# Second buffers for the softmax rows, shorter class rows, and other places and times for the gate and three weights

## The diff under test

There are two PL and two PC buffers in place of one each, used by turns, with semaphores of their own, so a softmax waits for the scatters of the softmax two before it. The waits for the two scatters stand apart, each before the weights that need it. The rows of PC have a pitch of 112 elements a head (1824 with the margin) in place of 128 (2080), in the scatter, the read back, the transposes and their copy. The gate of the first group of tokens goes where class scores stood, the two bias rows where V was staged. The wg pieces are issued in slots 0 to 7 (before: 4 to 11), the four wbig pieces one a slot in slots 21 to 24 (before: all in slot 15), the eight wo pieces one a slot in slots 23 to 30 (before: all in slot 23).

```diff
 PROW = H * 128 + 32
+
+CROW = H * WK + 32
 NEG = -30000.0
...
     dint("plimg", [TOK * PROW])
-    dint("pcimg", [TOK * PROW])
+    dint("pcimg", [TOK * CROW])
     dint("wbimg", [128 * 8192])
...
     d_gl, d_gc, d_gp = sems("d_gl", 2), sems("d_gc", 2), sems("d_gp", 2)
-    d_scl, d_scc = sem("d_scl"), sem("d_scc")
+    d_scl, d_scc = sems("d_scl", 2), sems("d_scc", 2)
     d_pc, d_vc, d_pl, d_vl = sems("d_pc", 2), sems("d_vc", 4), sems("d_pl", 6), sems("d_vl", 6)
...
     QS = [rw1[:, 4480 + i * 704:4480 + (i + 1) * 704] for i in range(2)]
-    PL, PC = rw1[:, 5888:5888 + PROW + 1], rt[:, 0:PROW + 1]
+
+    PL = [rw1[:, 5888:5888 + PROW], ry[:, WB:WB + PROW]]
+    PC = [rt[:, 0:CROW], ry[:, WB + PROW:WB + PROW + CROW]]
     TB = [rx[:, i * 704:(i + 1) * 704] for i in range(2)]
...
     wbig, wo_ = rw2, rq
-    gslot = {3: 4, 4: 3, 5: 0, 6: 1}
+
+    gate_home = {3: (rs, 0), 4: (ry, 3 * 4096), 5: (ry, 0), 6: (ry, 4096)}
     rqf = rq.bitcast(F32)
...
 
-    obr, fbr, sel = rs[0:2, 0:1024], rs[0:2, 1024:2048], rs[0:2, 2048:2176]
+    obr, fbr, sel = rv[0:2, 0:1024], rv[0:2, 1024:2048], rs[0:2, 3 * ROW - 128:3 * ROW]
     ofb, ohi, olo = rw1.bitcast(F32)[:, 0:16], rw1[:, 64:80], rw1[:, 80:96]
...
         def scatter(v):
+            s = v % 2
             e.wait_ge(v_p, 2 * v + 1)
...
                 e.dma_start(out=bass.AP(t["plimg"], (2 * v + k) * PROW, [[32 * PROW, 64], [1, PROW]]),
-                            in_=PL[k * 64:(k + 1) * 64, 0:PROW]).then_inc(d_scl, 16)
+                            in_=PL[s][k * 64:(k + 1) * 64, :]).then_inc(d_scl[s], 16)
             e.wait_ge(v_p, 2 * v + 2)
-            e.dma_start(out=bass.AP(t["pcimg"], v * 128 * PROW, [[PROW, 128], [1, PROW]]), in_=PC[:, 0:PROW]).then_inc(d_scc, 16)
+            e.dma_start(out=bass.AP(t["pcimg"], v * 128 * CROW, [[CROW, 128], [1, CROW]]), in_=PC[s]).then_inc(d_scc[s], 16)
 
...
                 e.wait_ge(p_tr, u - 1)
-            e.wait_ge(d_scc, 16 * (u + 1))
+            e.wait_ge(d_scc[u % 2], 16 * (u // 2 + 1))
             for k in range(2):
-                e.dma_start(out=sv(rk, RP[u % 2], [1, 2048], p0=k * 64, np_=64),
-                            in_=bass.AP(t["pcimg"], (u * 128 + k * 64) * PROW, [[PROW - 1, 64], [1, 2048]])).then_inc(d_pc[u % 2], 16)
+                e.dma_start(out=sv(rk, RP[u % 2], [1, H * WK], p0=k * 64, np_=64),
+                            in_=bass.AP(t["pcimg"], (u * 128 + k * 64) * CROW, [[CROW - 1, 64], [1, H * WK]])).then_inc(d_pc[u % 2], 16)
 
...
                 scatter(v)
-            if s == 17:
-                for q in range(3):
-                    e.wait_ge(d_c[q], 16 * ((NU - q + 2) // 3))
+            if s == 19:
+                for q in range(2):
+                    e.wait_ge(d_v[q], 16 * 14)
                 e.wait_ge(d_bw, 16)
...
                     e.dma_start(out=dst, in_=bass.AP(t["bimg"], k * D, [[2 * D, 2], [1, D]])).then_inc(d_br, 16)
-        e.wait_ge(d_scl, 32 * NU)
         for q in range(2):
-            e.wait_ge(d_v[q], 16 * 14)
+            e.wait_ge(d_scl[q], 32 * (NU // 2))
         for tt in range(3):
...
             for h in range(H):
-                tp = e.transpose(ph[:, b * 1024 + h * 128:b * 1024 + (h + 1) * 128],
-                                 sv(rk, RP[w % 2] + h * 128, [1, 128]), ident[:])
+                tp = e.transpose(ph[0:WK, b * 1024 + h * 128:b * 1024 + (h + 1) * 128],
+                                 sv(rk, RP[w % 2] + h * WK, [1, WK]), ident[:])
             tp.then_inc(p_tr, 1)
...
 
-            def weights(out, j0, slot0, *dims):
-
-                return e.tensor_tensor(sv(out.tensor, out.offset + j0, [128, 16], *([a, n] for a, _, n in dims)),
+            def weights(out, head, j0, slot0, *dims):
+
+                return e.tensor_tensor(sv(out.tensor, out.offset + j0, [head, 16], *([a, n] for a, _, n in dims)),
                                        sv(rx, T.offset + slot0 * 16, [1, 16], *([16 * b, n] for _, b, n in dims)),
...
             if v == 0:
-                e.wait_ge(g_zero, 2)
-            else:
-                e.wait_ge(d_scl, 32 * v)
-                e.wait_ge(d_scc, 16 * v)
-            weights(PL, 0, 33, (1, 1, 1))
-            weights(PL, 16, 0, (1, 1, 33)).then_inc(v_p, 1)
-            weights(PC, 40, 34, (2, 1, 4))
-            weights(PC, 0, 38, (16, 1, 3))
-            weights(PC, 36, 41, (9, 1, 2))
-            weights(PC, 24, 43, (1, 1, 1)).then_inc(v_p, 1)
+                e.wait_ge(g_zero, 3)
+            elif v >= 2:
+                e.wait_ge(d_scl[s], 32 * (v // 2))
+            weights(PL[s], 128, 0, 33, (1, 1, 1))
+            weights(PL[s], 128, 16, 0, (1, 1, 33)).then_inc(v_p, 1)
+            if v >= 2:
+                e.wait_ge(d_scc[s], 16 * (v // 2))
+            weights(PC[s], WK, 40, 34, (2, 1, 4))
+            weights(PC[s], WK, 0, 38, (16, 1, 3))
+            weights(PC[s], WK, 36, 41, (9, 1, 2))
+            weights(PC[s], WK, 24, 43, (1, 1, 1)).then_inc(v_p, 1)
 
...
                     e.wait_ge(p_op, s - 1)
+                gate, place = gate_home[3 + s // 4]
                 e.tensor_tensor(GA[s % 2].rearrange("p (a n) -> p a n", a=8), sv(ps, (4 - 2 * (s % 2)) * 512, [128, 8], [1, 128]),
-                                sv(ry, gslot[3 + s // 4] * 4096 + (s % 4) * 128, [512, 8], [1, 128]), ALU.mult).then_inc(v_gat, 1)
+                                sv(gate, place + (s % 4) * 128, [512, 8], [1, 128]), ALU.mult).then_inc(v_gat, 1)
             if 0 <= o < NQ:
...
                 e.wait_ge(p_pv, 2 * w - 2)
-            e.copy(rk[:, TP[w % 2]:TP[w % 2] + 2048], ph[:, (4 + 2 * (m % 2)) * 1024:(6 + 2 * (m % 2)) * 1024]).then_inc(e_qk[m % 2], 1)
+            e.copy(rk[0:WK, TP[w % 2]:TP[w % 2] + 2048], ph[0:WK, (4 + 2 * (m % 2)) * 1024:(6 + 2 * (m % 2)) * 1024]).then_inc(e_qk[m % 2], 1)
 
...
             if gn == 0:
-                e.wait_ge(d_wb[0], 16 * 8)
-                e.wait_ge(d_wb[1], 16 * 8)
-            e.tensor_scalar(ry[:, gslot[g] * 4096 + oc * 512:gslot[g] * 4096 + (oc + 1) * 512], TH[gn % 2],
+                for q in range(3):
+                    e.wait_ge(d_c[q], 16 * ((NU - q + 2) // 3))
+            home, place = gate_home[g]
+            e.tensor_scalar(home[:, place + oc * 512:place + (oc + 1) * 512], TH[gn % 2],
                             hifg[:, oc:oc + 1], hifg[:, oc:oc + 1], ALU.mult, ALU.add).then_inc(g_gate, 1)
 
+        e.wait_ge(g_w, k)
+        for q in range(2):
+            e.wait_ge(d_wb[q], 16 * 8)
+        e.memset(ry[:, WB:WB + PROW + CROW], 0.0).then_inc(g_zero, 1)
         e.wait_ge(p_pj, 112)
-        e.memset(PL, 0.0).then_inc(g_zero, 1)
+        e.memset(PL[0], 0.0).then_inc(g_zero, 1)
         for q in range(2):
             e.wait_ge(d_yt[q], 16 * (4 * NG - TURNED) // 2)
-        e.memset(PC, 0.0).then_inc(g_zero, 1)
+        e.memset(PC[0], 0.0).then_inc(g_zero, 1)
         for s in range(SLOTS):
...
                 gather(v)
-            if 4 <= s < 12:
-                piece(rw0, "wg", s - 4, d_wg[(s - 4) // 2])
-            if s == 15:
-                e.wait_ge(p_pj, 144)
-                for q in range(2):
-                    e.wait_ge(d_wb[q], 16 * 8)
-                for c in range(4):
-                    e.dma_start(out=wbig[:, c * 2048:(c + 1) * 2048],
-                                in_=bass.AP(t["wbimg"], c * 2048, [[8192, 128], [1, 2048]])).then_inc(d_wbl, 16)
+            if s < 8:
+                piece(rw0, "wg", s, d_wg[s // 2])
+            if 21 <= s < 25:
+                c = s - 21
+                if c == 0:
+                    e.wait_ge(p_pj, 144)
+                e.dma_start(out=wbig[:, c * 2048:(c + 1) * 2048],
+                            in_=bass.AP(t["wbimg"], c * 2048, [[8192, 128], [1, 2048]])).then_inc(d_wbl, 16)
             if s == 16:
...
                 e.wait_ge(p_qk, 80)
-                for c in range(8):
-                    piece(wo_, "wo", c, d_wol)
+            if 23 <= s < 31:
+                piece(wo_, "wo", s - 23, d_wol)
 
...
```

## What the kernel has to compute

```python
# x: (2, 8192, 1024) f32, H = 16 heads of 64; 44 OFFSETS: 0..32 and 48, 64, 96, ... 1536
def attn(x):                                   # pseudo-code of the reference
    q, k, v = heads(x @ qkv_w.T + qkv_b)
    for i, o in enumerate(OFFSETS):            # a token looks back o tokens
        lg[i] = (q . shift(k, o)) / 8 * (1 + q . scale_embed[i]) + pos_bias[i]
    p = softmax(where(pos >= o, lg, -1e30))    # over the 44 offsets
    out = sum_i p[i] * shift(v, OFFSETS[i]) * if_gain
    return (out * sigmoid(x @ gate_w.T + gate_b)) @ out_w.T + out_b
x = x + layernorm(attn(layernorm(x)))
x = x + layernorm(ffn(layernorm(x)))           # ffn: one 1024x1024 map built from two small factors
```

## Where the time went without the edit

| | |
|---|---|
| time, median of 3 runs | 767.92 us (750.82 to 813.22) |
| profiled execution: its time, its span on the slowest core | 752.65 us, 751.1 us |
| spans of the 8 cores | 737.8 to 751.1 us |
| granted clock of the cores | 0.908 to 0.921 |
| TensorE matmul busy | 610.3 us (81%) |
| VectorE, ScalarE, GpSimd busy | 359.9, 289.4, 243.2 us |
| chain that ended last | PE 56%, DMA 20%, DVE 10%, ACT 5%, issue 4% |
| DMA | 135.83 MB, mean 181 GB/s |

### Its profile

The page is one execution under the profiler, slowest core; times in us unless marked ns, Lnnn a source line. Parts: engine busy times, 40 slices in busy tenths (PEclk is TensorE's granted clock), DMA queues, the critical chain, the costliest instruction groups (busy, mean ns, idle before and its releaser), DMA issues.

```text
span 751.1 us, 13982 instructions; the slowest of 8 cores (737.8 to 751.1 us)
## 1 busy us (share of the span) xinstructions
PE 610.3 (81%) x4672; PEld 285.9 (38%) x4672; DVE 359.9 (48%) x766; ACT 289.4 (39%) x399; POOL 243.2 (32%) x315
## 2 busy tenths in 40 slices
PE   1787997899999979884965758676968999999980
PEld 1333443344444445442533434343522333333320
DVE  4543311233222225576677286711234877777741
ACT  3444542564333345523533425452601223333320
POOL 1034882885000023332323324352400133322241
PEclk9999998899999989996997888997977999999986
DMA  7984879764123167999987988696799899997230
GB/s 172 195 147 151 178 182 214 221 154 100 50 51 74 50 183 201 260 243 218 280 265 231 271 247 227 178 213 164 186 222 268 162 200 236 226 240 163 71 104 36
DMA packets 111884, 135.83 MB, mean 181 GB/s; under 512 B 75540, under 2 KB 76580, under 8 KB 111816
## 3 DMA queue, kind: packets, MB, share of 16 engines
q1 hardware_dynamic: 94344, 94.67, 49.0%
q0 software_dynamic: 16320, 40.19, 24.1%
q10 hardware_dynamic: 1152, 0.08, 0.1%
HBM read 79.06 MB, written 49.55 MB: 171 GB/s over the span
## 4 chain that ended last, share of the span: by engine, by line
PE 56%; DMA 20%; DVE 10%; ACT 5%; issue 4%; SPq 2%; POOL 1%; DVEq 0%; ACTq 0%; POOLq 0%
PE ps L369 21%; PE ps L491 16%; DMA pcimg<-rt 8%; PE ps L392 7%; DMA rk<-vimg 3%; DMA rx<-xs 3%; DMA vimg<-rv 3%; PE ps L489 3%; PE ps L448 2%; PE ps L426 2%; PE ps L483 2%; DMA rk<-pcimg 1%; ACT rt L754 1%; PE ps L460 1%; SPq L257 1%
## 5 line engine op out<-in xcount | busy, mean ns | idle before, releaser
L369 PE MATMUL ps<-ry,rw 128*128 128x512 f16 x960 | 233.4, 398 | 2.7 <-DVE ry L581 0.9
L369 PEld LDWEIGHTS ps<-ry,rw 128*128 128x128 f16 x960 | 93.6, 101 | 115.6 <-issue 24.9
L392 PE MATMUL ps<-rw,ry 128*128 128x512 f16 x448 | 115.1, 414 | 7.4 <-ACT rv L770 7.4
L392 PEld LDWEIGHTS ps<-rw,ry 128*128 128x128 f16 x448 | 44.3, 104 | 68.3 <-issue 28.1
L491 PE MATMUL ps<-rq,rw 128*128 128x512 f16 x256 | 67.3, 410 | 0.0
L589 DVE CAST rs<-ps 128x896 f16<-128x896 f32 x28 | 30.5, 1091 | 72.1 <-PE ps L411 70.4
L491 PE MATMUL ps<-rw 128*128 128x512 f16 x256 | 62.8, 390 | 0.0
L758 ACT ACTIVATE rk<-ps,cst 128x512 f16<-128x512 f32 x56 | 38.4, 686 | 49.1 <-PE ps L369 49.0
L770 ACT CAST rv<-ps 128x512 f16<-128x512 f32 x56 | 32.7, 587 | 50.6 <-PE ps L392 31.9
L1005 POOL TENSOR_TENSOR rq<-rq,rx 128x1024 f32<-128x1024 f32 x8 | 18.7, 2343 | 94.7 <-ACT rx L867 94.7
L966 POOL TENSOR_SCALAR ry<-rx,cst 128x512 f16<-128x512 f32 x32 | 25.5, 800 | 71.8 <-ACT rx L806 71.4
(11 more groups left out here) (91 smaller groups left out, 867.0 us busy)
## 6 DMA issues: line engine op xcount, KB each, us to landing
rx<-xs SPq DMA_DIRECT2D x28, 512.0 KB, 5.5
plimg<-rw SPq DMA_DIRECT2D x32, 260.0 KB, 4.8
pcimg<-rt SPq DMA_DIRECT2D x16, 520.0 KB, 7.0
rk<-pcimg SPq DMA_DIRECT2D x32, 256.0 KB, 8.1
vimg<-rv SPq DMA_DIRECT2D x28, 256.0 KB, 4.7
simg<-rs SPq DMA_DIRECT2D x32, 224.0 KB, 2.9
cimg<-rs SPq DMA_DIRECT2D x16, 448.0 KB, 4.6
rk<-vimg POOLq DMA_DIRECT2D x32, 224.0 KB, 6.1
```

Source lines behind the costliest of these rows:

```text
L369: mm = e.matmul(pbank(n), w[:, wof:wof + 128], ry[:, (g % 4) * 4096 + ic * 512:(g % 4) * 4096 + (ic + 1) * 512], start=(ic == 0), stop=(ic ...
L392: mm = e.matmul(pbank(n), ry[:, yo:yo + 128], rw2[:, half * 4096 + ic * 512:half * 4096 + (ic + 1) * 512], start=(ic == 0), stop=(ic == 7))
```

## Expected

No engine fills the slots; a loop through softmax, scatter and in-order queues paces them, with DMA near its limit. Taking 11 us and 10 us, together 21 us, off 752.65 us gave about 731 us, range 713 to 749 us.

## Timing with the edit

The edit saved 3.4% of the run time.

The changed kernel takes 0.9656 of the time before (95% interval 0.96 to 0.9711): faster, by about 26 us. The profiled execution took 726.34 us where the one before took 752.65 us, and the mean span of the eight cores fell from 744.9 to 718.0 us. (The medians over all runs, 760.1 and 736.27 us, include runs with one die disturbed; the ratio does not.)

The account below looks back on a forecast made before the run.

Parts of the forecast that it names:

- The output weights: Class blocks of V queue behind eight wo pieces issued at once (19.62 us chain wait); one piece a slot returns about 10 us.
- The row buffers: In the 32 slots, two buffers remove nearly all of VectorE's 20.3 us wait for the previous softmax's scatter; 11 us counted.
- a few per cent of the traffic: Class rows shorter by an eighth were said to take only this much off DMA traffic; no time counted.
- The discount for full DMA engines: In the slots, DMA share 0.98 makes earlier scatters wait in the same engines: 21 us counted of 30 at best.
- The final stage: The stage after the slots was said to be untouched and to keep its length.
- The way to the other side: DMA is the real limit, moved weights delay gathers, class blocks and final stage: about 750 us; chance 0.32 within 2%.

## Afterwards

### Why the prediction was right, and which of its terms were off

The forecast was 731 us (21 us off 752.65 us, which is 731.65); measured were 726.34 us in the profiled execution and a ratio of 0.9656, about 26 us. The main cause of the outcome is that two stalls between the class scores and the end of the class turns were shortened. The larger single one, 11.4 us of the 26.9 us on the mean of the cores, was the class blocks of V waiting behind eight pieces of the output weights; the other was each softmax waiting for the scatter of the one before. The first was forecast rightly. In the second the total came near the forecast in part by luck: one term was too large, and another, left out of the sum, made up for it.

The output weights, forecast at 10 us: right. In the kernel before, all eight pieces were issued within 4 us on the queue that also brings the class blocks; they landed 9.0 to 20.9 us later, and one turn slot (the slots that turn the class weights are numbered 0 to 15; this is slot 11) started 18.1 us after the last instead of 6.6. With the pieces alone put back into one slot, that step was 19.5 us again and the kernel was 11.7 us slower on the mean of the cores. In the four kernels with all pieces in one slot the step takes 16.7 to 19.5 us, in the four with the pieces spread 5.2 to 7.3 us. The Trainium skill, page DMA: Bandwidth & Descriptors, section "Two DMAs through the same engine are not ordered", says that within one queue of one DMA engine descriptors start in order. The traces agree as far as they show it: in the kernel before, the last of the eight pieces landed at 513.3 us and the class block issued behind it at 514.0 us, 19.6 us after its issue where 6.1 is the median.

The row buffers, forecast at 11 us out of 20.3 us that VectorE waited: the step that failed was the size of this term, and what it was credited to. The wait did vanish. But with the wait for the scatter just before put back in the changed kernel, it lasted only 7.7 us on the mean of the cores and cost 6.7 us in the profiled execution (720.7 to 724.7 us over three executions, against 718.0 and 718.1). The forecast had given the buffers what belonged in part to the rows, which it brushed aside as a few per cent of the traffic. With the shorter rows alone, the kernel before ran at 0.9964 of its time (0.9932 to 0.9995), and VectorE's wait for the scatter fell from 18.2 to 12.3 us on the mean of the cores. So the small share of the traffic was no measure of what the rows were worth; the 5.9 us that came off the wait were nearer.

From slot 0 to turn slot 10 the gain is 14.7 us where 11 were forecast. A row of kernels, each with one thing more of the change, divides it:

| up to turn slot 10 | us from slot 0 | gain | VectorE's wait for the scatter, us |
|---|---|---|---|
| before | 226.8 | | 18.2 |
| with the shorter rows | 222.5 | 4.3 | 12.3 |
| and the gate's new place, all else undone | 221.3 | 1.2 | 12.6 |
| and the weights at their new times | 219.0 | 2.3 | 7.7 |
| and the second buffers in use: the whole change | 212.1 | 6.9 | none |

Each line is one profiled execution, and executions of one kernel differ by up to 6 us on the mean of the cores (before: 738.7 to 744.9 us), so the small parts are orders of magnitude; the gate's 1.2 us did not show in the timed executions. The row also depends on its order. With the second buffers in use, the feed-forward weights all in one earlier slot again (ratio 0.9643) and the gate weights four slots later again (0.9606) each left the changed kernel where it was. Undone together, the two, the burst and the one-buffer wait cost 18.1 us; one by one 11.7 us for the burst, 6.7 us for the wait, and 0 and 0.4 us for the two.

The discount for full DMA engines was wrong in its reason: 30 us were at hand, and 9 of them were struck off since the DMA share was 0.98. In the same 30 us the changed kernel moved 271 GB/s at a share of 0.96, the one before 256 GB/s, and elsewhere in the changed kernel the share reached 1.13. The share counts the time that packets take, not the bytes, and it left room. That the discounted sum came near all the same is luck: without it the buffers would have been put at 20.3 us, about three times the 6.9 us that they gave, because the rows and the times of the weights had a part in the same wait.

The final stage, forecast to keep its length: right. From turn slot 11 on, every kernel took 229.8 to 231.7 us, so what was gained in the slots came through to the end whole. The way to the other side, in which the last weights hold up the final stage and nothing is gained, did not come about. In small something like it did: the feed-forward pieces at their later place held up the class rows of turn slot 9 (10.6 us to landing, 7.0 us with the pieces in the earlier slot), while those of turn slot 0 came sooner for the move (5.3 us against 10.3).

### What to carry to other kernels

Big loads that are needed late should not be issued in one burst on the queue that also brings small, urgent ones: spread over the slots, the same bytes gave 11 us here. Moving a load is not yet a gain: the feed-forward pieces gave at one place what they took at another. A wait that a profile shows has several parents (the missing buffer, the length of the transfer, what else is in flight), and its length is shared among them; whoever prices one change at all of it counts the others' share too: here 18.2 us of wait were 6.9 us of time for the buffers. And a DMA share near 1 is not by itself a reason to strike off a gain.

### What was not expected of the hardware

The scatter of the class rows (SBUF to DRAM, 128 rows) fell from 7.1 to 5.1 us at the median of core 1, 28%, as its rows went from 4,160 to 3,648 bytes, 12%. That core is an extreme: over the eight cores the medians were 5.6 to 7.1 us before (mean 6.4) and 5.1 to 6.5 us with the shorter rows alone (mean 5.5), 15% less. What differs by more is the kind of packet. With the shorter rows alone a 3,648-byte packet took 148 to 161 ns on the mean of a core, while the 4,160-byte packets left, those of the scatter of the near offsets with its wide stride, took 243 to 266 ns. The kernel before, where both kinds have 4,160 bytes, separates length from stride in part: while no near scatter was in flight, the packets of the class rows took 163 to 192 ns (with the shorter rows 144 to 153 ns), and those of the near scatter, with no class rows in flight, 279 to 292 ns. So most of the difference goes with the scatter and its stride, and the smaller part with the length.

Where TensorE stood still for half of a stretch, the granted clock was low too: 0.66 with 10.20 of 20 us busy in the kernel before (500 to 520 us), and 1.00 with 20.00 us busy in the 20 us after it. The mean granted clock of that core went from 0.909 to 0.926 with no change to its matmuls' sizes but the narrower transposes.
